# Layer norm of a graph network's node table: a stage of its own, or inside the first turns of the gather

**Trace summary.** One profiled execution on the slowest core, in us unless ns is written; L12 is line 12 of the kernel. 1 busy time (PEld: TensorE's weight loads), 2 busy tenths in 40 slices (PEclk: granted clock), 3 DMA queues, 4 the chain that ended last, 5 costly groups with the idle time before them and its releaser, 6 DMA issues. The chain is left out here.

```text
span 5095.7 us, 87621 instructions
## 1 busy us (share of the span) xinstructions
PE 4157.0 (82%) x24996; PEld 3776.0 (74%) x24997; DVE 2615.5 (51%) x9389; ACT 868.3 (17%) x2619; POOL 3479.2 (68%) x3768
## 2 busy tenths in 40 slices
PE   0677777777777777769888899898888998689998
PEld 0567677677677676758888888888888888568887
DVE  7433333333333333336666666666666675544444
ACT  2100000010001000011222222222222221241111
POOL 0677777777777777767777777777777777235554
PEclk9767767777777777659999999999999998599999
DMA  7444443433433443334455555544554545322222
GB/s 213 144 116 118 119 118 117 118 118 117 119 118 117 119 118 118 115 100 120 139 153 148 148 147 151 149 145 147 151 149 144 148 147 153 99 73 73 73 73 70
DMA packets 360922, 639.48 MB, mean 125 GB/s; under 512 B 105293, under 2 KB 230093, under 8 KB 360701
## 3 DMA queue, kind: packets, MB, share of 16 engines
q0 software_dynamic: 171840, 469.16, 32.0%
q1 hardware_dynamic: 181333, 155.10, 9.7%
q10 hardware_dynamic: 7632, 13.77, 0.7%
HBM read 548.72 MB, written 89.00 MB: 125 GB/s over the span
## 5 line engine op out<-in xcount | busy, mean ns | idle before, releaser
L405 PEld LDWEIGHTS sums<-sel,rows 128*128 128x128 f32 x13312 | 1941.9, 228 | 730.3 <-DMA rows<-xn,idx 387.1
L405 PE MATMUL sums<-sel,rows 128*128 128x64 f32 x13312 | 1964.8, 312 | 604.4 <-DVEq L524 315.3
L458 POOL DMA_INDIRECT rows<-h,idx x1632 | 1557.5, 954 | 516.5 <-issue 504.3
L458 POOL DMA_INDIRECT rows<-xn,idx x1632 | 1549.8, 950 | 497.1 <-issue 497.1
L413 DVE TENSOR_SCALAR sel<-cols,rel_now,wgt_now 128x64 f32<-128x64 f32 x3360 | 778.4, 335 | 7.8
L419 DVE TENSOR_TENSOR agg<-agg,sums 128x128 f32 x832 | 240.1, 289 | 837.5 <-issue 408.9
L622 DVE TENSOR_TENSOR pre<-z,b_g 128x256 f32<-128x256 f32 x98 | 41.6, 424 | 550.4 <-PE z L617 550.4
L1826 PE MATMUL e_hidden_ps<-tokens_t,w 128*128 128x256 f32 x1248 | 278.1, 381 | 0.9 <-ACT tokens_t L1850 0.9
L1838 PE MATMUL y_ps<-w,e_hidden 128*128 128x256 f32 x1248 | 277.5, 381 | 0.0
L997 PE MATMUL hidden_ps<-xt,w 128*128 128x128 f32 x1568 | 252.5, 284 | 15.7 <-ACT msg_t L1118 15.4
L1826 PEld LDWEIGHTS e_hidden_ps<-tokens_t,w 128*128 128x128 f32 x1248 | 238.6, 191 | 34.1 <-ACT tokens_t L1850 1.3
(11 more groups left out here) (230 smaller groups left out, 4772.6 us busy)
## 6 DMA issues: line engine op xcount, KB each, us to landing
rows<-xn,idx POOLq DMA_INDIRECT x1632
rows<-h,idx POOLq DMA_INDIRECT x1632
w<-in_ffn_w SPq DMA_DIRECT2D x16, 1024.0 KB, 7.8
ln_rows<-in_x SPq DMA_DIRECT2D x52, 256.0 KB
xn<-ln_normed ACTq DMA_DIRECT2D x52, 256.0 KB, 4.3
kv_tile<-xn SPq DMA_DIRECT2D x98, 128.0 KB, 2.1
h<-h_rows SPq DMA_DIRECT2D x98, 128.0 KB, 1.9
tile<-xn SPq DMA_DIRECT2D x98, 128.0 KB
```

Source lines behind the costliest of these rows:

```text
L405: last = nc.tensor.matmul(sums[:, g, h, :], rows[:, u, k, h * P:(h + 1) * P], sel[:, u, k, :], start=(c == 0), stop=(c == GROUP - 1))
L458: nc.gpsimd.indirect_dma_start(out=rows[:, u, k, :], out_offset=None, in_=source, in_offset=bass.IndirectOffsetOnAxis(ap=of[:, u, k:k + 1] ...
```

**Timings so far.**

- time, median of 3 runs: 5094.68 us (5094.46 to 5095.78)
- the profiled execution's own time: 5097.45 us
- its span in the trace: 5095.7 us
- TensorE busy: 4157.0 us (82%)
- GpSimd busy: 3479.2 us (68%)
- VectorE busy: 2615.5 us (51%)
- ScalarE busy: 868.3 us (17%)

**Computes.**

```
def layernorm(x, eps=1e-05):
    return (x - mean(x)) / sqrt(var(x) + eps)

def gcn_layer(x, W, b, edge_weight, src, dst):
    msgs = (x @ W)[src] * edge_weight[:, None]
    return segment_sum(msgs, dst, 12500) + b

xn = layernorm(x)
h = elu(gcn_layer(xn, W1, b1, ...))
h = elu(gcn_layer(h, W2, b2, ...))
x = x + h + linear_attention(xn, ...)
x = x + top1_experts(layernorm(x), ...)
```

**Patch.**

`prepare` is gone; `opening` does its work inside the gather of layer one. Turns 0 to 13 (`EARLY`) fetch raw rows from the input `x`, and each group of four slots is normed in the row buffer: statistics on VectorE, the root as logarithm and exponential on ScalarE, a shift on VectorE, and the norm itself as four scale-and-bias activations on ScalarE. TensorE waits for the normed group where it waited for the landed one. The table `xn` is made beside this in 26 units of four rows to a partition, on the same engines and by the same steps, up to two units in a turn; the fetches from turn 14 on wait for the whole table and read it. The attention's tile of a turn waits for the unit of the table that holds it. Both halves of `agg` are now zeroed on ScalarE, and the constant weights are loaded late in the gather. The core of the diff:

```diff
+UNIT = 4
+EARLY = 14
+LN_UNITS = NT // UNIT
+LN_SLOTS = 4
+SETS = 4
+FIRST_LN = 3
+def ln_units_of(t):
+    twice = LN_UNITS - FIRST_LN - (EARLY - 1)
+    if t >= EARLY - 1:
+        return None, None
+    first = FIRST_LN + t + min(t, twice)
+    return first, first + 1 if t < twice else None
...
+def opening(nc, m, sb, sem, rows, rows_loaded, dst_rows):
...
+    def load_unit(sp, b):
+        if b is None:
+            return
+        if b >= LN_SLOTS:
+            sp.wait_ge(xn_stored[b % LN_SLOTS], 16 * (b // LN_SLOTS))
+        sp.dma_start(x_tiles[:, b % LN_SLOTS, :, :], x_units[b]).then_inc(x_loaded[b % LN_SLOTS], 16)
+    def normed_tile(sp, t):
+        b = t // UNIT
+        sp.wait_ge(xn_stored[b % LN_SLOTS], 16 * (b // LN_SLOTS) + 16)
+    def sp_first(sp):
+        sp.dma_start(m.first_idx[:, 0, :], m.in_src[0]).then_inc(first_loaded[0], 16)
+        sp.dma_start(dst_rows[:, :, :], m.in_dst_rows.rearrange("t (g e) -> t g e", g=TURN)).then_inc(edges_loaded, 16)
+        for b in range(2):
+            load_unit(sp, b)
+        sp.dma_start(m.dst_rel[:, 0:NCH].bitcast(I32), m.in_dst).then_inc(dst_loaded, 16)
+        sp.dma_start(m.first_idx[:, 1, :], m.in_src[1]).then_inc(first_loaded[1], 16)
+        sp.dma_start(m.wgt[:, 0:NCH], m.in_wgt).then_inc(wgt_loaded, 16)
+        for b in range(2, LN_SLOTS):
+            load_unit(sp, b)
...
+    def sp_turn(sp, t):
+        for b in ln_units_of(t - 1):
+            if b is not None and b >= LN_SLOTS:
+                load_unit(sp, b)
...
+    def pool_normed(pool):
+        for s in range(LN_SLOTS):
+            wait_apart(pool, xn_stored[s], 16 * ((LN_UNITS - 1 - s) // LN_SLOTS + 1), m.pool_passed)
...
+    def statistics(dve, c, tiles):
+        s = c % SETS
+        if c >= SETS:
+            wait_apart(dve, unit_normed, c - SETS + 1, m.passed)
+        for j in range(UNIT):
+            last = nc.vector.bn_stats(stats[:, s, j, :], tiles[:, j, :])
+        last.then_inc(unit_step, 1)
+        dve.wait_ge(unit_step, c + 1)
+        for j in range(UNIT):
+            last = nc.vector.bn_aggr(mv[:, s, j, :], stats[:, s, j, :])
+        last.then_inc(unit_var, 1)
+    def finish(dve, c):
+        s = c % SETS
+        dve.wait_ge(unit_root, c + 1)
+        nc.vector.scalar_tensor_tensor(shift[:, s, :], mv[:, s, :, 0], -1.0, rstd[:, s, :], ALU.mult, ALU.mult
+                                       ).then_inc(unit_ready, 1)
...
+    def root(act, c):
+        s = c % SETS
+        act.wait_ge(unit_var, c + 1)
+        nc.scalar.activation(rstd[:, s, :], mv[:, s, :, 1], ACT.Ln, bias=eps[:, 0:1]).then_inc(unit_log, 1)
+        act.wait_ge(unit_log, c + 1)
+        nc.scalar.activation(rstd[:, s, :], rstd[:, s, :], ACT.Exp, scale=-0.5).then_inc(unit_root, 1)
...
+    def normalise(act, c, tiles):
+        s = c % SETS
+        act.wait_ge(unit_ready, c + 1)
+        for j in range(UNIT):
+            last = nc.scalar.activation(tiles[:, j, :], tiles[:, j, :], ACT.Identity, bias=shift[:, s, j:j + 1],
+                                        scale=rstd[:, s, j:j + 1])
+        last.then_inc(unit_normed, 1)
...
+    def tile_normalise(act, b):
+        if b is not None:
+            c = number["ln", b]
+            normalise(act, c, tiles_of(b))
+            act.wait_ge(unit_normed, c + 1)
+            act.dma_start(xn_units[b], tiles_of(b)).then_inc(xn_stored[b % LN_SLOTS], 16)
...
+    def act_units(act):
+        wait_apart(act, eps_set, 1, m.act_passed)
+        wait_apart(act, tables_done, 2, m.act_passed)
+        tile_root(act, 0)
+        tile_root(act, 1)
+        tile_normalise(act, 0)
+        tile_normalise(act, 1)
+        row_root(act, 0, 0)
+        row_root(act, 0, 1)
+        row_normalise(act, 0, 0)
...
+def gather(nc, m, layer, source, mixer, denser, opens=False):
...
+        start = opening(nc, m, sb, sem, rows, rows_loaded, dst_rows) if opens else None
+        peeled = max(dense.peeled, EARLY // 2) if opens else dense.peeled
...
+                def fetch(u, of, source=source):
                     for k in range(SLOTS):
                         nc.gpsimd.indirect_dma_start(
                             out=rows[:, u, k, :], out_offset=None, in_=source,
                             in_offset=bass.IndirectOffsetOnAxis(ap=of[:, u, k:k + 1], axis=0)
                         ).then_inc(rows_loaded[u][k // (GROUP * SUB)], 16)
 
+                if opens:
+                    start.pool_first(pool)
                 for u in range(2):
-                    fetch(u, m.first_idx)
-                with pool.Fori(1, loops) as i:
+                    if opens:
+                        wait_apart(pool, start.first_loaded[u], 16, m.pool_passed)
+                        if u:
+                            wait_apart(pool, start.edges_read, 1, m.pool_passed)
+                    fetch(u, m.first_idx, m.x if opens else source)
+                def turn(i, u, source):
+                    pool.wait_ge(idx_loaded[u], 16 * i)
+                    wait_apart(pool, rows_used[u], i, m.pool_passed)
+                    fetch(u, idx, source)
+                unrolled = EARLY // 2 if opens else 1
+                for i in range(1, unrolled):
                     for u in range(2):
-                        pool.wait_ge(idx_loaded[u], 16 * i)
-
-                        wait_apart(pool, rows_used[u], i, m.pool_passed)
-                        fetch(u, idx)
+                        turn(i, u, m.x)
+                if opens:
+                    start.pool_normed(pool)
+                with pool.Fori(unrolled, loops) as i:
+                    for u in range(2):
+                        turn(i, u, source)
...
+                if opens:
+                    start.dve_spans(dve)
+                    start.tile_statistics(dve, 0)
+                    start.tile_statistics(dve, 1)
+                    start.tile_finish(dve, 0)
+                    start.tile_finish(dve, 1)
+                    start.dve_tables(dve)
                 take(0, 0)
                 mix.dve_begin(dve)
-                nc.vector.memset(m.agg[:, 0, :], 0.0).then_inc(agg_zeroed, 1)
+                if opens:
+                    start.row_statistics(dve, 0, 0)
+                    start.row_statistics(dve, 0, 1)
+                    start.row_finish(dve, 0, 0)
+                    start.tile_statistics(dve, 2)
+                    start.row_finish(dve, 0, 1)
+                    start.row_statistics(dve, 0, 2)
+                    start.tile_finish(dve, 2)
+                else:
+                    nc.vector.memset(m.agg[:, 0, :], 0.0).then_inc(agg_zeroed, 1)
                 dense.dve_begin(dve)
                 wait_apart(dve, agg_zeroed, 2, m.passed)
 
                 def turn(i, u):
                     t = 2 * i + u
+                    is_open = is_early(i, u)
                     dense.dve(dve, i, u, 0)
                     mix.dve(dve, i, u, 0)
+                    if is_open:
+                        start.row_finish(dve, t, 2)
+                        mix.dve(dve, i, u, 1)
+                        start.row_statistics(dve, t, 3)
+                        mix.dve(dve, i, u, 2)
+                        start.row_finish(dve, t, 3)
+                        dense.dve(dve, i, u, 2)
                     if not before_first(i, u, 1):
                         dve.wait_ge(summed, t)
                         dve.sem_inc(m.passed, 1)
                     take(t + 1, 1 - u)
-                    mix.dve(dve, i, u, 1)
-                    dense.dve(dve, i, u, 1)
-                    mix.dve(dve, i, u, 2)
-                    dense.dve(dve, i, u, 2)
+                    if is_open:
+                        start.tile_statistics(dve, ln_units_of(t)[0])
+                    else:
+                        mix.dve(dve, i, u, 1)
+                        dense.dve(dve, i, u, 1)
+                        mix.dve(dve, i, u, 2)
+                        dense.dve(dve, i, u, 2)
                     low = load_values(nc, mybir.EngineType.DVE, m.table[0:1, bass.ds(t, 1), 0:TURN], N - 1)
                     first, end = load_values(nc, mybir.EngineType.DVE, m.table[0:1, bass.ds(t, 1), TURN:TURN + 2], NP)
                     wait_apart(dve, summed, t + 1, m.passed)
@@ -523,19 +701,64 @@
                                 wait_apart(dve, further_step, further_steps * w + g + 2, m.passed)
                     dve.sem_inc(turn_added, 1)
                     mix.dve(dve, i, u, 3)
-
-                two_by_two(dve, loops, turn, dense.peeled)
+                    if is_open:
+                        before, between = ln_units_of(t)
+                        start.tile_finish(dve, before)
+                        start.row_statistics(dve, t + 1, 0)
+                        start.row_statistics(dve, t + 1, 1)
+                        start.row_finish(dve, t + 1, 0)
+                        start.tile_statistics(dve, between)
+                        start.row_finish(dve, t + 1, 1)
+                        start.row_statistics(dve, t + 1, 2)
```

(320 more changed lines are left out.)

227 lines of the change are left out of this document (14 added, 213 removed).

**Predicted.** Took gather one as bound by GpSimd's issue of row fetches. Start near 50 us and turns of 8 x 25 + 5 x 29 = 345 us saved about 30 us: 5065 us expected, 8 times in 10 between 5020 and 5108.

**After the run.** Run time stayed within half a per cent, down by 0.3%.

| | before | after |
|---|---|---|
| time, median of 8 runs | 5095.86 us (5088.16 to 5102.11) | 5080.76 us (5074.46 to 5084.76) |
| ratio | | 0.997, 95% interval 0.996 to 0.9981 |
| span of the profiled execution | 5095.7 us | 5072.8 us |
| first fetch of gather one starts | 149.45 us | 3.59 us |
| fetch of turn 14 starts | 430.11 us | 411.64 us |

The kernel is 15.1 us faster. The first fetch moves forward by 145.9 us; at the fetch of turn 14 only 18.5 us of that are left, and gather two starts 19.2 us sooner. So 127.4 us are given back inside the turns that the change rewrote. The 19.2 us lie inside the interval of the gain at the end, about 10 to 20 us.

A forecast was written before the change was run, and what follows sets the result against it.

The forecast's parts named there:

- The kernel before bounded by its fetches: Gather one, old kernel: GpSimd's issue at 1.25 us a fetch makes a turn 20.07 us, turn 14's fetch near 430 us.
- the first fetch within 10 us: Gather one, new kernel: the first fetch goes out within some 10 us, against 149.45 us before.
- the first products near 50 us: Turn 0, new kernel: products can't start before spans, tables and first norms, some 50 us by estimate.
- About 7 us from a turn's window additions to the next turn's first product: Early turns: two units of statistics, a root and a norm, some 7 us, don't overlap and precede the next product.
- 1.5 us a unit: Norm of a four-row unit on ScalarE: about 4 x 0.37 = 1.5 us, and two small operations.
- 15.2 us of TensorE in a turn: Early turns: TensorE works 15.2 us in each, after the norm of the rows.
- the strongest way to a slower kernel: Early turns: TensorE granted less than 0.69, turns of 31 us, 23 us lost, about 5118 us; slower given 0.19.
- The additions right behind TensorE's work: Early turns: window additions, 1.56 us, follow TensorE's 15.2 us; selection and a table unit come between only from turn 8.
- The sum: Thirteen early turns, 8 x 25 + 5 x 29 = 345 us, put turn 14's fetch near 395 to 400 us.
- The forecast's 7, 15.2 and 1.56 us: Early turn's chain: norm steps some 7 us, TensorE 15.2 us, window additions 1.56 us; put at about 25 us.
- the 29 us from turn 8 on: Turns from 8: selection (3.66 us) and a table unit stand behind the product z, about 29 us a turn.

**Why the prediction was wrong: half the gain.**

5065 us was forecast, 30 us of gain; 5080.76 us and 15.1 us were measured. The direction held and the time lay inside the range of 5020 to 5108 us, but the gain was half of the forecast.

- **The main cause of the small gain.** Without the norm stage the first fetch starts at 3.59 us instead of 149.45, and 127.4 of those 145.9 us are given back before the fetch of turn 14. About 31 us go at the start, where GpSimd sits idle for 30.2 us between the second and the third turn's fetches, as turn 0's products begin only at 46.05 us and the next turn's at 73.21. The other 96 us go in the twelve turns after that, which take 27 to 31 us each where the fetches need 20. What stretches them most is the norm of the turn's own rows, which now stands between landing and product: left out, the fetch of turn 14 came 91.2 us sooner. With the table's units left out it came 52.2 us sooner, and with the address loads moved alone 36.1 us. The three share a chain, so they don't add up.
- **The kernel before bounded by its fetches, 20.07 us a turn, so that turn 14 is fetched near 430 us.** Held: it was 430.11.
- **In the new kernel the first fetch within 10 us, the first products near 50 us.** Held: 3.59 and 46.05 us.
- **About 7 us from a turn's window additions to the next turn's first product, for two units of statistics, a root and a norm.** Held: 6.7 us in turn 3. The norm was sized at 1.5 us a unit from copies out of PSUM at 0.37 us each; in the new kernel four of them take 2.06 us. The Trainium skill, "VectorE: DVE Perf Modes", section "The TRN2 errata — SBUF-src ops pay a fixed extra latency per instruction", charges ScalarE more cycles per instruction for an SBUF source than for one in PSUM, 224 against 172 beside the elements; by it 256 elements would be an estimated 400 against 357 ns at that table's 1.2 GHz. The trace agrees for the copies out of PSUM (350 and 357 ns on average in the first 420 us) and shows more, 587 ns, for the norm with its scale and bias per row.
- **15.2 us of TensorE in a turn.** Held, at 14.5 us in turn 3. That its clock would fall further, to turns of 31 us, was given as the strongest way to a slower kernel; the granted clock did fall, from 0.69 to 0.64, but at the same 0.64 the first eight turns took 24.0 instead of 27.0 us once VectorE's reads were moved (next point).
- **The additions right behind TensorE's work ("and the additions follow").** This step failed. In turn 3 TensorE is through at 141.62, and the additions start at 145.59: 4 us that the forecast had at nothing before turn 8. By then VectorE has only just made the next turn's selection (to 140.8), and a table unit's statistics (to 142.5) and its reads of six window addresses and bounds from the table still stand ahead of the additions; the reads alone take 2.5 to 3.1 us, 3.5 in one turn. In the kernel before they were hidden behind the wait for TensorE (9.02 us before one turn's additions); once VectorE is late, they show. With nothing changed but these reads, put where VectorE waits for the projection, the kernel took 5041.0 us: 24.0 us a turn up to turn 8 and 26.9 after it.
- **The sum.** Turns of 26.96 instead of 25 us (8 of them) and 29.68 instead of 29 (5), 4 us less at the start: 15.7 + 3.4 - 4 = 15.1 us, which takes the forecast of 395 to 400 us for turn 14's fetch to the measured 411.64. Luck made the miss smaller. The forecast's 7, 15.2 and 1.56 us add up to 23.8 and were put at about 25, which took in 1.2 of the missing us a turn. And the 29 us from turn 8 on came near although the reads were missing from them too: with the reads moved, these turns took 26.9 us, so the rest of that sum was some 2 us too high.

**What to carry to other kernels.**

When a stage ahead of a loop is folded into the loop's first turns, price the turn as a chain: what its engines do one after another between two releases of the scarce buffer, not what each is busy with. Work that an engine did for free inside a wait, here the reads of addresses, comes onto the chain as soon as that engine is the late one; put it ahead of a wait that remains. Norming rows where they land costs a hand-over between engines for every group, and that cost more here than making the table beside it (91.2 against 52.2 us at the fetch of turn 14, each left out alone).

**What was not expected of the hardware.**

- Reading six words of a table into VectorE's registers shows in no row of its own, only as 2.5 to 3.1 us of idle time (3.5 in one turn) put down to "issue" before the operation that needs them. It was gone once the reads were moved.
- TensorE's granted clock in gather two differed between kernels that have the same instructions there: over 600 us it was 0.97 in the new kernel and 0.90 in the one that left the fetched rows un-normed. At one place in the new kernel the four products with the attention's output weights took 1.13 us, after a wait of 0.93 us, and the 16 window products behind them 1.89 us. In the other kernel the same four, after a wait of 0.92 us, took 2.03 us, and the 16 behind them 3.52 us, the lower of the two clock levels (1.2 instead of 2.4 GHz):

```profile
3007.53 1.13 PE L1215 MATMUL row_ps<-w_m,msg_t 128*128 128x256 f32 x4 [0.93 <-ACT msg_t L1340]
...
3008.49 1.89 PE L524 MATMUL sums<-sel,rows 128*128 128x64 f32 x16
```

```profile
3015.20 2.03 PE L1214 MATMUL row_ps<-w_m,msg_t 128*128 128x256 f32 x4 [0.92 <-ACT msg_t L1339]
...
3017.03 3.52 PE L525 MATMUL sums<-sel,rows 128*128 128x64 f32 x16
```

  From gather two's first fetch to the end the other kernel took 169 us longer. What sets this off, and whether the other values in its rows have a part in it, stays open.
